# Projected queries, keys and values of a recurrent block: squares, rotation sums and the second value copy move to other engines

### Which function is being tuned?

```python
def _layer(x, wqkv, qs, ksc, wo, lg, lb, w1, b1, w2, b2):
    h = shift_token(x)
    q, k, v = jnp.split(h @ wqkv, 3, axis=-1)      # each then split into 8 heads of 64
    q = l2norm(q) * qs
    k = l2norm(k) * ksc
    q, k = rotary_xpos(q, k)                       # q * cos * scale + rotate_half(q) * sin * scale
    o = local_attention(q, k, v)                   # each window of 64 sees itself and the one before
    x = x + o @ wo
    h = layernorm(shift_token(x)) * lg + lb
    a, g = jnp.split(h @ w1 + b1, 2, axis=-1)
    return x + (a * jax.nn.gelu(g)) @ w2 + b2
```

### Which lines change?

Per tile, ScalarE made seven reads of the three projected banks (two of them on half of the partitions, one of those left out in the last tile): a square and a copy of the queries, the same of the keys, and three copies of the values into two arrays (`V_s`, shifted by 64 tokens, and `V_f`). Now it makes three, one copy per bank. GpSimd squares the copied queries and keys; VectorE still sums them. The two sums of the rotation move from VectorE to GpSimd. `V_s` is filled from `V_f` by two transfers. The positions of the steps in a tile (`AT`) and the timetables (`F_AT`, and slightly `B_TIMES` and `H_TIMES`) are other numbers, left out here; the plan of the banks takes the new positions.

```diff
+AT = {"sums": 2.9, "root": 3.98, "scale": 6.31, "turn": 10, "scores": 12, "top": 12.77, "exp": 14.84, "probs": 16.35, "values": 18.36, "back": 22.6, "wo": 25.27}
...
         a_var, a_rstd, b_var, b_rstd = sem("a_var"), sem("a_rstd"), sem("b_var"), sem("b_rstd")
-        f_sq, f_root, f_turned, f_rot = (sem(n) for n in ("f_sq", "f_root", "f_turned", "f_rot"))
+        f_square, f_sq, f_root, f_turned, f_summed, f_rot = (sem(n) for n in ("f_square", "f_sq", "f_root", "f_turned", "f_summed", "f_rot"))
+        f_shared = [sem(f"f_shared{t}") for t in range(NT)]
...
@@ -1149,6 +1152,18 @@
             sp.dma_start(x_b[:], x1_a[:]).then_inc(f_x_kept, 16)
             sp.wait_ge(*before.brought("wout", "act"))
             sp.dma_start(s_b[:], s_n[:]).then_inc(f_s_kept, 16)
+
+        def share_sync(r, sp, fk):
+
+            def tile(l, t):
+                yield LAYER_AT + LAYER * l + TILE * t + 1.2
+                sp.wait_ge(*fk.brought(("fv", l, t), "act"))
+                sp.dma_start(V_s[0:FW, t], V_f[0:FW, t]).then_inc(f_shared[t], 16)
+                if t + 1 < NT:
+                    sp.dma_start(V_s[FW:P, t + 1], V_f[FW:P, t]).then_inc(f_shared[t], 16)
+
+            for l in range(DEPTH):
+                yield from woven(*(tile(l, t) for t in range(NT)))
         def b_tensor(r, pe, bk):
             yield 1
@@ -1426,15 +1441,26 @@
             pool.wait_ge(*nth(r, b_var, 1))
             nc.gpsimd.tensor_tensor(rs_b[:, 1, :], rs_b[:, 0, :], minus_half[:, 0:NT], ALU.pow).then_inc(b_rstd, 1)
-        def f_gpsimd(r, pool):
+        def f_gpsimd(r, pool, fk):
             def tile(l, t):
                 n, at = NT * l + t, LAYER_AT + LAYER * l + TILE * t
-                yield at + 4
+                yield at + 1
+                if n >= 2:
+                    pool.wait_ge(*nth(r, f_sq, n - 1))
+                pool.wait_ge(*fk.brought(("fk", l, t), "act"))
+                nc.gpsimd.tensor_tensor(sq[:, t % 2], qk_raw[:, t % 2], qk_raw[:, t % 2], ALU.mult).then_inc(f_square, 1)
+                yield at + AT["root"]
                 pool.wait_ge(*nth(r, f_sq, n + 1))
                 nc.gpsimd.tensor_tensor(rn[:, t % 2], ss[:, t % 2], minus_half[:], ALU.pow).then_inc(f_root, 1)
-                yield at + 5.5
+                yield at + AT["scale"]
+                pool.wait_ge(*nth(r, f_turned, n + 1))
+                cos, sin = (turned[:, :, c].rearrange("p a (h d) -> p a h d", d=FD) for c in range(2))
+                for lo in (0, FD // 2):
+                    hi = FD // 2 - lo
+                    last = nc.gpsimd.tensor_tensor(cos[:, :, :, lo:lo + 32], cos[:, :, :, lo:lo + 32], sin[:, :, :, hi:hi + 32], ALU.add)
+                last.then_inc(f_summed, 1)
                 pool.wait_ge(*nth(r, f_root, n + 1))
-                pool.wait_ge(*nth(r, f_turned, n + 1))
+                pool.wait_ge(*nth(r, f_summed, n + 1))
                 nc.gpsimd.tensor_tensor(qk_raw[:, t % 2].rearrange("p a (h d) -> p a h d", d=FD),
                                         turned[:, :, 0].rearrange("p a (h d) -> p a h d", d=FD),
                                         rn[:, t % 2].rearrange("p (a h) -> p a h", a=2).unsqueeze(3)
@@ -1487,6 +1513,8 @@
             def values_f(l, t, a):
                 pe.wait_ge(*fk.brought(("fprobT", l, t, a), "act"))
+                if a == 0:
+                    pe.wait_ge(*nth(r, f_shared[t], PER[f_shared[t].num] // DEPTH * (l + 1)))
                 ps = fk.take(pe, ("fav", l, t, a))
                 for c in range(PAIRS):
                     for w, V in enumerate((V_s, V_f)):
@@ -1596,31 +1624,22 @@
                 l2, t2 = divmod(n - 2, NT)
                 yield at
                 if n >= 2:
-                    act.wait_ge(*nth(r, f_sq, n - 1))
                     act.wait_ge(*fk.made(("qkT", l2, t2, 1)))
                 for a, product in enumerate(("fq", "fk")):
                     if a:
-                        yield at + 0.4
-                    bring((product, l, t), sq[:, t % 2, a, :], ACT.Square, last=False)
-                    yield at + 0.2 + 0.4 * a
+                        yield at + 0.3
                     bring((product, l, t), qk_raw[:, t % 2, a, :])
-                yield at + 0.8
+                yield at + 0.6
                 ps = fk.full(act, ("fv", l, t))
-                v = ps[:].rearrange("p (h d) -> p h d", d=FD)
-                nc.scalar.activation(V_s[0:FW, t, :, 0:FD], v[0:FW], ACT.Copy)
-                yield at + 0.9
-                if t + 1 < NT:
-                    nc.scalar.activation(V_s[FW:P, t + 1, :, 0:FD], v[FW:P], ACT.Copy)
-                    yield at + 1
-                nc.scalar.activation(V_f[:, t, :, 0:FD], v, ACT.Copy).then_inc(f_emptied["act"], 1)
+                nc.scalar.activation(V_f[:, t, :, 0:FD], ps[:].rearrange("p (h d) -> p h d", d=FD), ACT.Copy).then_inc(f_emptied["act"], 1)
                 for a, dst in enumerate((qT[:, t % 2], kT[:, :, FW + t * P:FW + (t + 1) * P])):
-                    yield at + 10 + 0.2 * a
+                    yield at + AT["turn"] + 0.2 * a
                     if a == 0 and n >= 2:
                         act.wait_ge(*fk.made(("ffirst", l2, t2, 1)))
                     ps = fk.full(act, ("qkT", l, t, a))
                     nc.scalar.activation(dst, ps[:].rearrange("p (c q) -> p c q", q=P), ACT.Copy).then_inc(f_emptied["act"], 1)
                 for a in range(2):
-                    yield at + 13 + 0.3 * a
+                    yield at + AT["exp"] + 0.3 * a
                     act.wait_ge(*fk.brought(("ffirst", l, t, a), "dve"))
                     if n >= 2:
                         act.wait_ge(*fk.made(("fav", l2, t2, a)))
...
@@ -1675,33 +1694,27 @@
             def tile(l, t):
                 at, n = LAYER_AT + LAYER * l + TILE * t, NT * l + t
-                yield at + 3
+                yield at + AT["sums"]
                 raw = qk_raw[:, t % 2]
-                cos, sin = (turned[:, :, c].rearrange("p a (h d) -> p a h d", d=FD) for c in range(2))
-                dve.wait_ge(*fk.brought(("fk", l, t), "act"))
+                dve.wait_ge(*nth(r, f_square, n + 1))
                 link(nc.vector.tensor_reduce(out=ss[:, t % 2], in_=sq[:, t % 2].rearrange("p a (h d) -> p (a h) d", d=FD),
                                              op=ALU.add, axis=AX.X))
                 nc.vector.tensor_scalar(ss[:, t % 2], ss[:, t % 2], 1e-24, None, ALU.max).then_inc(f_sq, 1)
                 for a in range(2):
-                    yield at + 3.5 + 0.5 * a
+                    yield at + AT["sums"] + 0.5 + 0.5 * a
                     if n and a == 0:
                         dve.wait_ge(*nth(r, f_rot, n))
                     last = nc.vector.tensor_tensor(
                         turned[:, a].rearrange("p c (h d) -> p c h d", d=FD),
                         raw[:, a].rearrange("p (h d) -> p h d", d=FD).unsqueeze(1).to_broadcast([P, 2, FH, FD]),
                         rotf[:, l, 2 * a:2 * a + 2, t, :].unsqueeze(2).to_broadcast([P, 2, FH, FD]), ALU.mult)
-                link(last)
-                for lo in (0, FD // 2):
-                    yield at + 4.5 + lo / FD
-                    hi = FD // 2 - lo
-                    last = nc.vector.tensor_tensor(cos[:, :, :, lo:lo + 32], cos[:, :, :, lo:lo + 32], sin[:, :, :, hi:hi + 32], ALU.add)
                 last.then_inc(f_turned, 1)
                 for a in range(2):
-                    yield at + 12.6 + 0.3 * a
+                    yield at + AT["top"] + 0.3 * a
                     nc.vector.tensor_reduce(out=nmax_f[:, t, a], in_=fk.full(dve, ("ffirst", l, t, a))[:].rearrange("p (c k) -> p c k", k=P),
                                             op=ALU.max, axis=AX.X, negate=True).then_inc(emptied, 1)
                 for a in range(2):
-                    yield at + 19.2 + 0.3 * a
+                    yield at + AT["values"] + 0.2 + 0.3 * a
                     ps = fk.full(dve, ("fav", l, t, a))[:, 0:PAIRS * (FD + 1)].rearrange("p (c d) -> p c d", d=FD + 1)
                     link(nc.vector.reciprocal(rden_f[:, a], ps[:, :, FD]))
                     if n >= 2 and a == 0:
```

More of the change, by code:

```diff
@@ L59 @@
 A_TIMES = ((14, 15, 106, 113), (4.4, 8.1, 103.6, 104.7))
-B_TIMES = ((0, 1, 4, 5, 17, 25), (120.6, 127.5, 135.3, 143.5, 166, 185.6))
-H_TIMES = ((0, 30), (130.6, 189.6))
+B_TIMES = ((0, 1, 4, 5, 17, 25), (120.6, 127.5, 137, 143.5, 166, 185.6))
+H_TIMES = ((0, 30), (130.6, 188.9))
 FEED = ((0, 180), (0, 296))
 F_AT = {
-        "tensor": ((1, 6.05, 6.4, 6.42, 7, 8.05, 9.15, 9.55, 9.7, 10.2, 10.7, 11.8, 12.1, 13, 16.8, 17.2, 18.4, 20,
[8 rows of a table removed]
-        "scalar": ((1, 2, 7.4, 8.55, 9.55, 11, 11.2, 12, 12.4, 12.7, 12.8, 16.4, 18.1, 19.4, 19.7, 21.9, 22, 22.2,
[6 rows of a table removed]
-        "vector": ((4, 5, 6.55, 7.1, 8.8, 9.4, 9.9, 10.9, 11.4, 13.4, 13.6, 16.8, 19.3, 20.2, 20.5, 22.2, 25.9, 29.8,
[5 rows of a table removed]
```

(25 more changed lines are left out.)

### What did one profiled run look like?

The page is one execution under the profiler, slowest core; times in us unless marked ns, Lnnn a source line. Parts: engine busy times, 40 slices in busy tenths (PEclk is TensorE's granted clock), DMA queues, the critical chain, the costliest instruction groups (busy, mean ns, idle before and its releaser), DMA issues.

```text
span 4045.0 us, 95789 instructions
## 1 busy us (share of the span) xinstructions
PE 3390.5 (84%) x40152; PEld 2040.2 (50%) x40152; DVE 2618.2 (65%) x5256; ACT 2397.0 (59%) x4766; POOL 968.9 (24%) x543
## 2 busy tenths in 40 slices
PE   5787798888888898888889898888889898888876
PEld 4266445454454545454454545454454545454554
DVE  7321567667666767767766667667666667667554
ACT  1442365756656565766656575756656575756654
POOL 2511112222222212222222212222222212222222
PEclk7699699989989899999999899999999899999998
DMA  5244101010000101010100101110100101010000
GB/s 167 79 144 138 34 18 29 26 29 26 23 26 12 29 21 29 26 29 26 29 21 13 30 23 27 26 29 26 29 21 12 30 21 29 26 29 26 4 12 3
DMA packets 130505, 139.73 MB, mean 35 GB/s; under 512 B 17972, under 2 KB 112542, under 8 KB 129566
## 3 DMA queue, kind: packets, MB, share of 16 engines
q1 hardware_dynamic: 120368, 104.77, 9.7%
q0 software_dynamic: 9712, 28.85, 2.2%
HBM read 80.87 MB, written 35.39 MB: 29 GB/s over the span
## 4 chain that ended last, share of the span: by engine, by line
PE 53%; DVE 20%; ACT 8%; issue 6%; POOL 3%; DMA 0%; SPq 0%; POOLq 0%; ACTq 0%; DVEq 0%
PE bank L967 5%; PE bank L980 4%; PE bank L1518 4%; PE bank L354 4%; PE bank L1562 4%; PE bank L951 3%; PE bank L1504 3%; PE bank L1475 3%; PE bank L1494 3%; ACT prob_a L1036 3%; PE bank L1213 3%; DVE nmax_a L1091 2%; PE bank L1485 2%; DVE nmax_a L1080 2%; PE bank L1461 2%
## 5 line engine op out<-in xcount | busy, mean ns | idle before, releaser
L1434 POOL TENSOR_TENSOR rn<-ss,minus_half 128x16 f32<-128x16 f32 x128 | 447.1, 3493 | 1593.3 <-DVE ss L1684 1593.2
L1036 ACT ACTIVATE prob_a<-bank 128x512 f32<-128x512 f32 x1024 | 586.3, 603 | 318.9 <-PE bank L980 314.7
L1091 DVE TENSOR_REDUCE nmax_a<-bank 128x1 f32<-128x512 f32 x768 | 510.5, 686 | 243.6 <-PE bank L951 236.6
L1580 ACT ACTIVATE area<-bank 128x512 f32<-128x512 f32 x640 | 353.6, 601 | 144.9 <-PE bank L1518 140.1
L980 PE MATMUL bank<-Qst_a,Kst_a 74*128 74x512 bf16 x1024 | 389.3, 399 | 44.4 <-DVE nmax_a L1091 34.4
L951 PE MATMUL bank<-Kst_a,Qst_a 72*128 72x512 bf16 x768 | 311.7, 406 | 38.7 <-ACT prob_a L1036 32.1
L967 PE MATMUL bank<-prob_a,V_a 128*9 128x512 f32 x2048 | 273.2, 606 | 40.5 <-ACT prob_a L1036 37.7
L1689 DVE TENSOR_TENSOR turn_f<-area,rotf 128x1024 f32<-128x1024 f32 x256 | 307.1, 1222 | 0.0
L1438 POOL TENSOR_TENSOR area<-turn_f,rn 128x1024 f32<-128x1024 f32 x128 | 243.6, 1903 | 244.7 <-DVE turn_f L1697 243.0
L1393 DVE TENSOR_REDUCE max_b<-bank 128x8 f32<-128x512 f32 x192 | 131.8, 686 | 206.6 <-PE bank L1213 205.4
L1701 DVE TENSOR_REDUCE nmax_f<-bank 128x4 f32<-128x512 f32 x256 | 170.6, 683 | 82.3 <-PE bank L1475 82.1
(11 more groups left out here) (289 smaller groups left out, 7293.9 us busy)
## 6 DMA issues: line engine op xcount, KB each, us to landing
Qst_a<-dq_a SPq DMA_DIRECT2D x192, 96.0 KB
Kst_a<-dk_a SPq DMA_DIRECT2D x192, 96.0 KB
dq_a<-prob_a SPq DMA_DIRECT2D x80, 128.0 KB, 2.4
dk_a<-prob_a SPq DMA_DIRECT2D x48, 128.0 KB, 2.4
area<-xs_d SPq DMA_DIRECT2D x39, 128.0 KB, 4.4
ys_d<-otok_f SPq DMA_DIRECT2D x39, 128.0 KB, 1.9
x_a<-in_x_in SPq DMA_DIRECT2D x16, 256.0 KB, 3.1
xs_d<-turn_f SPq DMA_DIRECT2D x4, 1024.0 KB, 10.3
```

The lines of the kernel that those rows point to most:

```text
L1036: nc.scalar.activation(dst, bk.full(act, product)[0:rows, :], func, **kw).then_inc(a_emptied["act"], 1)
L1091: nc.vector.tensor_reduce(out=nmax_a[:, g, t, j:j + 1], in_=bk.full(dve, f)[:], op=ALU.max, axis=AX.X, negate=True).then_inc(emptied, 1)
L1434: nc.gpsimd.tensor_tensor(rn[:, t % 2], ss[:, t % 2], minus_half[:], ALU.pow).then_inc(f_root, 1)
L1580: ins = nc.scalar.activation(dst, fk.full(act, product)[rows, cols], func, **kw)
```

### How long did it take before?

| | us |
|---|---|
| time, median of 3 runs | 4047.82 (4041.39 to 4049.93) |
| the profiled execution: its own time / its span | 4047.3 / 4045.0 |
| TensorE matmul busy | 3390.5 (84%) |
| VectorE busy | 2618.2 (65%) |
| ScalarE busy | 2397.0 (59%) |
| GpSimd busy | 968.9 (24%) |
| mean granted TensorE clock | 0.923 of full speed |

### Did it help?

Run time went up by 2.9%.

The changed kernel takes 4157.44 us (median of 8 runs, 4147.6 to 4171.62) against 4045.2 us before (8 runs, 4031.08 to 4049.93): ratio 1.0286, 95% interval 1.0265 to 1.0306. It is slower by 112 us. The profiled executions have spans of 4142.7 us and 4045.0 us.

The account below looks back on a forecast made before the run. TensorE was taken to bound the kernel. VectorE's 55 us and ScalarE's 30 us gained, less GpSimd's 50 us, made net 35 us less: 4012 us forecast, range 3950 to 4075 us.

Parts of the forecast that it names:

- The step that failed: Per tile, copies to GpSimd's product: chain grows from about 7 to about 11 us, mostly hidden by new positions and GpSimd's idle time.
- TensorE bounds the kernel, and only its waits count: Whole kernel: TensorE's matmuls busy 3390.5 of 4045.0 us; relieving other engines pays only within some 650 us it is not busy.
- ScalarE loses 290 us of reads, VectorE 166 us; GpSimd gains 540 us: Over 128 tiles: ScalarE sheds squares and value copies, VectorE the rotation sums; GpSimd gains about 4.2 us per tile.
- A tenth of ScalarE's time and a third of VectorE's come off the chain, 30 and 55 us: Chain that ends last: of ScalarE's removed 290 us 30 us count, of VectorE's removed 166 us 55 us.
- GpSimd's added work gives back 50 us: GpSimd's squares and rotation sums: about a tenth of the added 540 us returns as lost time, 50 us.
- The transfers cost nothing: Value transfer filling V_s, about 2 us, has until the attention's last product and should cost nothing.
- The strongest way to the other side: TensorE waits before the transposes in a third of tiles, 2 us net, ending near 4080 us; chance of slower overall 0.24.

### Why was the prediction wrong?

Forecast were 4012 us, faster; measured were 4157.44 us, slower by 112 us (ratio 1.0286, 1.0265 to 1.0306). The step that failed is the one that let the new positions and timetables hide most of the longer chain of a tile: they got no term of their own in the sum, and with squares and rotation sums left where they were they cost 98 us.

**The main cause.** In the new timetable TensorE comes to the transposes of layer 1's first tile (layer 1 is the second of the two) right behind that layer's first projections and stands still, waiting for GpSimd's product, 8.06 us in every sequence (9.12 us in the last): 130 us in all. Before, it did 12.8 us of work in the 15.7 us from the first of these projections to the transposes; now it does 7.2 us in 15.2 us. That the stall comes with the order and not with the moved work: with squares and rotation sums back on ScalarE and VectorE, the new timetables kept a stall of 7.34 us in nearly every sequence (115.7 us in all), and the kernel was still 98 us slower than before, in its trace by 80 us more of waits and no more of busy time. That the stall costs time: leaving out part of that one tile's normalization shortened the wait by 39.4 us in total and the time by 40 us in the medians, 26 us in the profiled executions, while a like cut in the kernel before gave a ratio of 1.0003. That the remaining 90 us of the stall would come back at such a rate is inferred and not shown. A try to take the stall away by putting one stretch of the old order back says that it need not: with the old work on the engines 13.1 us of this wait were left, but the kernel ended slower, at a ratio of 1.0354. The wait for `xn_n` was 47 us more and that for `V_l` 24 us more than without that stretch, and above all TensorE's own busy time was 61 us more. With the moved work on GpSimd the stall shrank to between 1.6 and 3.2 us in all but the last sequence, and the ratio was 1.0541. No order was found here that is free of both.

**What the moved work costs.** Under the new timetables, moving squares and rotation sums together cost about 17 us (ratio 1.0286 against 1.0243, intervals that just overlap). The squares' move is the dear part, 28 us (1.0286 against 1.0217 with the squares back on ScalarE); the sums' move was rather a gain, of 10 to 16 us in the two pairs that differ by it alone (1.0217 against 1.0243, and 1.0286 against 1.0325, the intervals overlapping in both). Under the old timetables the whole move cost about 150 us against the kernel before (3.7%). So the two do not add up: counted in one sequence the order costs 98 us and the moved work 17 us, counted in the other the moved work costs 150 us and the new order gives some 34 us back. The new order suits the new work better than the old order does, but the change as a whole has no version here that beats the kernel before.

Point by point:

- *TensorE bounds the kernel, and only its waits count.* Right, and the right place to look: its waits grew by 79 us and its busy time by 23 us.
- *ScalarE loses 290 us of reads, VectorE 166 us; GpSimd gains 540 us.* Nearly right as busy times: 205, 163 and 609 us. ScalarE lost 128 us of squares and 132 us of value copies by their groups, less than the 290 us reckoned from instruction counts times the mean, and the new order cost it 32 more loads of function tables (144 against 112, at 1.283 us each, 41 us), as functions of different tables now alternate more often.
- *A tenth of ScalarE's time and a third of VectorE's come off the chain, 30 and 55 us.* Not so for the part that was tried. Taking two of the value reads off ScalarE, 126.8 us of its time, left the kernel before at a ratio of 1.000 (0.9979 to 1.0021); the waits for ScalarE and VectorE only changed places. Taking the sums off VectorE was worth 10 to 16 us under the new timetables, not 55 us. Shares of a chain were applied to an engine's removed work without asking which wait ended last at the place where the work was removed.
- *GpSimd's added work gives back 50 us.* Under the new timetables squares and sums together cost about 17 us net, under the old ones 150 us. The sum had no row for what a busy GpSimd does to VectorE: VectorE's 128x4 instruction on `rs_b`, 170 ns before, took 1728 ns in the mean in the changed kernel, where it stands beside GpSimd's product.
- *The transfers cost nothing.* Right: the same ratio of 1.000.
- *The chain of a tile grows from about 7 to about 11 us, and the new positions hide most of it, since GpSimd is idle between the tiles.* This is the step that failed. The growth was about right: from the first projection to the end of the product it was 11.7 us and became 15.2 us. The hiding was assumed, and the new order, which came in as the reason for it, was put at no cost. GpSimd's idle time says nothing of what TensorE finds to do; the timetable does, and its numbers, left out of the diff as printed, told it: interpolated at slots 66 and 76, the old tensor timetable projects layer 1's first tile at 107.3 and transposes it at 133.6, the new one at 102.2 and 105.0. The prediction read the change of the timetables as a remedy for the longer chain; at this tile they do the opposite.
- *The strongest way to the other side: TensorE stands before the transposes 2 us in a third of the tiles.* The place was right, the size wrong: 8.06 us in one tile of eight, with 46 us more spread over 32 others, so 176 us where 2 us in a third of 128 tiles make 85 us. The time given for this way, 4080 us, does not follow either: 85 us on top of the 4048 us of the kernel before make 4133 us, near what was measured. It had been held the less likely one.

On the sums the Trainium skill bears as well: its page GPSIMD Engine Reference, section 4.1 Engine selection, puts a two-input elementwise operation at about twice VectorE's time on GpSimd. The trace agrees: 1328 ns against 686 ns, 1.94 times. Its page TensorE: Matmul & The Clock Gate, section Part 2: What happens when you issue a matmul, says that matmuls stay in program order and only weight loads are pulled ahead. The trace agrees: in the 8.06 us of the stall not one later matmul ran; the next projections came 1.8 us behind the start of the transposes. Whether their operands were there earlier is not shown.

### What carries over to other kernels?

Where several stages are woven into one fixed order per engine, read the new order before the new durations: for each place where an engine waits on a chain through other engines, set the chain's length (here 15 us) against the work that stands between in the waiting engine's own order (7 us after, 13 us before). Relief of an engine is not time: 127 us off ScalarE moved waits from one place to another and left the time as it was. Work, positions and timetables that change together should be timed apart, in both sequences, as their costs need not add up. A large wait that has the same length in every period, like the 8.06 us in 15 of 16 sequences here, is a reason to look at the order at that place first. A shorter stall is a gain only if the order that shortens it keeps TensorE as busy elsewhere.

### What did the runs show of the hardware?

- GpSimd's power does not shrink with its columns in proportion: 16 columns took 3.49 us in the mean before, four columns 1.01 us, one column 1.47 us.
- VectorE's instructions with a tensor and per-row numbers as input (`TENSOR_SCALAR`) took longer while GpSimd worked on two large inputs. In the changed kernel the 128x4 one on `rs_b` started at 2235.61 us and ended at 2237.44 us, with GpSimd's product (2235.51 to 2237.41 us); its mean was 1728 ns against 170 ns before. With the new work in the old order the 128x128 one on `gate_b` took 1716 ns in the mean against 214 ns before.
- The power took 3493 ns in the mean before and 3715 ns in the changed kernel, at the same shape. It was 3713 ns too with the old work in the new order, and 3500 ns with the new work in the old order, so it goes with the order, that is with what the other engines do meanwhile, and not with GpSimd's own load. Which of them it is was not tried.
- TensorE's granted clock over the stretch with the stall was 0.82, against 0.90 in the stretch before; over 6 of the 8 us in which no matmul ran it was 0.58, and over the first 5 us behind the stall 0.52. The two levels are 2.4 and 1.2 GHz, so TensorE went back to work at the lower one: four projections behind the transposes took 3.35 us, four of the same form ahead of the stall 1.88 us.

```profile
2239.23 3.35 PE L1546 MATMUL bank<-wqkv_s,hT_f 128*128 128x512 f32 x4
```

- The mean granted clock of the run fell from 0.923 to 0.905, and matmul busy time rose by 22.8 us for the same 40152 matmuls. So this stall is charged a second time in the matmuls behind it, 1.5 us in these four alone; how much of the 22.8 us this is was not separated, as the kernel before has such places too.
